# Memory's last step summed by TensorE, semaphores cleared one stage later, and the first transfers of local attention reordered

**Profiler page.** How to read it: one execution, slowest core, us unless ns; L and a number is a source line. 1 busy time by engine, 2 the same in 40 slices (tenths; PEclk the granted TensorE clock), 3 DMA queues, 4 the chain that set the end, 5 groups by cost and what they waited for, 6 DMA issues and landing times. The chain is left out here.

```text
span 1808.3 us, 34787 instructions; the slowest of 8 cores (1791.4 to 1808.3 us)
## 1 busy us (share of the span) xinstructions
PE 1515.7 (84%) x12554; PEld 1128.9 (62%) x12554; DVE 1258.9 (70%) x3191; ACT 1004.0 (56%) x2447; POOL 482.9 (27%) x650
## 2 busy tenths in 40 slices
PE   7898885789998798799996896799999966876767
PEld 4566673368787698577876884444444434766657
DVE  5755977578998565699985665288888826763854
ACT  4312421558887544488885442257777743852662
POOL 3335832144443000544430002100000014402410
PEclk8898986778999899899998998779999988987898
DMA  4100000021000100210001002422222102011000
GB/s 107 36 12 25 27 3 0 1 71 32 17 11 7 33 18 1 62 40 15 13 6 35 30 19 90 136 59 63 62 61 72 39 3 80 4 52 62 20 7 15
DMA packets 42859, 65.40 MB, mean 36 GB/s; under 512 B 8426, under 2 KB 26496, under 8 KB 41024
## 3 DMA queue, kind: packets, MB, share of 16 engines
q1 hardware_dynamic: 41472, 62.04, 11.9%
q0 software_dynamic: 288, 0.79, 0.1%
q10 hardware_dynamic: 928, 0.34, 0.1%
HBM read 51.78 MB, written 8.52 MB: 33 GB/s over the span
## 5 line engine op out<-in xcount | busy, mean ns | idle before, releaser
L2317 DVE TENSOR_REDUCE ah_mpart<-ah_ps_m 128x1 f32<-128x1024 f32 x192 | 228.2, 1217 | 54.3 <-PE ah_ps_m L2357 54.2
L2278 ACT ACTIVATE ah_pm<-ah_ps_s 128x512 f32<-128x512 f32 x384 | 204.6, 597 | 59.1 <-PE ah_ps_s L2375 54.4
L1403 POOL TENSOR_TENSOR wa_turned<-wa_by_cos,wa_by_sin 128x1024 f32<-128x1024 f32 x43 | 102.1, 2375 | 280.3 <-DVE wa_by_sin L1518 280.3
L2357 PE MATMUL ah_ps_m<-ah_k_st,ah_q_st 48*128 48x512 f32 x384 | 153.0, 477 | 27.6 <-DVE ah_mpart L2317 15.3
L1454 ACT ACTIVATE wa_pr<-wa_pr,wa_nmx 128x256 f32<-128x256 f32 x336 | 166.9, 509 | 6.8 <-DVE wa_nmx L1566 5.2
L2375 PEld LDWEIGHTS ah_ps_s<-ah_q_st,ah_k_st 50*128 50x128 f32 x512 | 81.4, 188 | 95.3 <-ACT ah_pm L2278 75.5
L2375 PE MATMUL ah_ps_s<-ah_q_st,ah_k_st 50*128 50x512 f32 (+1 forms) x512 | 135.7, 375 | 4.9 <-issue 2.6
L1395 POOL TENSOR_TENSOR wa_rn<-wa_ssm,consts 128x16 f32<-128x16 f32 x43 | 127.0, 2954 | 3.6
L1472 ACT ACTIVATE wa_pT<-wa_ps_p 128x512 f32<-128x512 f32 x168 | 92.5, 597 | 60.8 <-PE wa_ps_p L1674 60.6
L1560 DVE CUSTOM_DVE_ANT_0 wa_pr<-wa_ps_s,wa_mask 128x256 f32<-128x256 f32 x336 | 121.8, 419 | 4.9 <-PE wa_ps_s L1725 4.7
L1674 PE MATMUL wa_ps_p<-identity,wa_pr 128*128 128x128 f32 x672 | 103.7, 291 | 22.3 <-ACT wa_pr L1463 17.4
(11 more groups left out here) (297 smaller groups left out, 4456.1 us busy)
## 6 DMA issues: line engine op xcount, KB each, us to landing
lw_stage<-in_l_w_dram SPq DMA_DIRECT2D x36, 256.0 KB, 3.5
ah_k_st<-k_parts SPq DMA_DIRECT2D x32, 256.0 KB
lw_stage<-in_l_wqkv_dram SPq DMA_DIRECT2D x24, 256.0 KB, 3.2
wa_table_in<-in_l_table_all_dram SPq DMA_DIRECT2D x32, 128.0 KB
k_parts<-ai_parts SPq DMA_DIRECT2D x16, 256.0 KB
ah_k_st<-k_parts SPq DMA_DIRECT2D x32, 128.0 KB
ah_q_st<-q_parts SPq DMA_DIRECT2D x32, 96.0 KB
late<-inner SPq DMA_DIRECT2D x42, 63.5 KB
```

The costliest lines, as they stand in the source:

```text
L1403: nc.gpsimd.tensor_tensor(turned[:, :, :], by_cos[:, :, :], by_sin[:, :, :], ALU.add).then_inc(sum_done, 1)
L2278: nc.scalar.activation(pm[:, i % RING * COLS:(i % RING + 1) * COLS], ps_s[i % 3][:, :], ACT.Exp, scale=DF ** -0.5).then_inc(p_ready, 1)
L2317: nc.vector.reduce_max(mpart[:, u, i // 2, i % 2:i % 2 + 1], ps_m[i % 2][:, :, :].rearrange("p a k -> p (a k)"), AX_X).then_inc(max_done, 1)
L2357: mm = nc.tensor.matmul(ps_m[i // 2 % 2][:, i % 2, :], q_st[MAX_ROWS, u, t * P:(t + 1) * P].bitcast(F32R), k_st[MAX_ROWS, u, ch * COLS:(ch ...
```

**Timings so far.**

| what | value |
|---|---|
| median of 3 runs | 1796.58 us |
| profiled execution: its time, and the span of its slowest core | 1810.05 us, 1808.3 us |
| TensorE busy | 1515.7 us (84%) |
| VectorE busy | 1258.9 us (70%) |
| ScalarE busy | 1004.0 us (56%) |
| GpSimd busy | 482.9 us (27%) |
| `memory_out`, 263 to 291 us: granted clock at 263 to 267, 267 to 270, 273 to 276 us | 0.60, 1.00, 0.81 |
| last work of the stage before local attention ends, its own first work starts | 359.04 us, 359.89 us |
| first projection of q over, second tile's projection of v begins | 365.30 us, 370.77 us |

**Task.**

```python
def _L0_attn_ref(x, ...):              # called with layernorm(x)
    ...                                # q, k, v, gate, and the scan that gives Y
    Y = Y.transpose(1, 0, 2, 3).reshape(b, t, hs)
    out = Y @ out_w.T + out_b
    hres = x + out
    mu = jnp.mean(hres, axis=-1, keepdims=True)
    var = jnp.mean((hres - mu) ** 2, axis=-1, keepdims=True)
    return (hres - mu) / jnp.sqrt(var + 1e-05) * ln_g + ln_b

def _L1_ffn_ref(x, ...):               # two layers, and it is called twice
    for l in range(DEPTH):             # windowed attention, then a gated MLP
        h = shift_token(x)
        q, k, v = jnp.split(h @ wqkv[l], 3, axis=-1)
        q, k = l2norm(q) * qs, l2norm(k) * ksc
        q, k = rotary_xpos(q, k)       # by a table of cos and sin
        x = x + local_attention(q, k, v) @ wo[l]
        h = shift_token(x)             # half of each row comes from the token before
        ...                            # layernorm, w1, gelu gate, w2
    return x

x = x + 0.5 * ffn0(layernorm(x))
x = x + _L0_attn_ref(layernorm(x))
x = x + 0.5 * ffn0(layernorm(x))
x = x + 0.5 * _L1_ffn_ref(layernorm(x))
x = x + _L1_attn_ref(layernorm(x))
x = x + 0.5 * _L1_ffn_ref(layernorm(x))
```

**Change tried.**

`Sems.close` no longer clears or meets; it puts its semaphores on a list, and GpSimd clears the list at the beginning of its program in the next block. One clear and one meeting of all engines stand at the very end. In `memory_out` TensorE puts `z` into the accumulator by a product with the identity matrix, VectorE takes the statistics straight from the accumulator, and of each unit's two tiles one is scaled by ScalarE and added by GpSimd. In `window_attention` the first table is requested before the mask, each table and the mask have waits of their own, the first row of a shifted tile is requested ahead of the other rows, and `load.high` and `load.low` run one step of the pipeline later and last in it. In the diff, `Sems.clear_retired(nc)` at the head of GpSimd's program is added to every other stage too; that is left out below.

```diff
@@ -109,6 +109,7 @@
 
 
     phases = 0
+    retired = []
 
     def __init__(self, nc):
         self.nc, self.made = nc, []
@@ -120,8 +121,13 @@
         return s
 
     def close(self):
-        self.nc.clear_and_free_semaphores(self.made)
-        self.nc.all_engine_barrier()
+        Sems.retired += self.made
+
+    @staticmethod
+    def clear_retired(nc):
+        if Sems.retired:
+            nc.clear_and_free_semaphores(Sems.retired)
+        Sems.retired = []
 
 
 class LnBuffers:
@@ -251,6 +257,7 @@
 
             @block.gpsimd
             def _(pool):
+                Sems.clear_retired(nc)
 
                 if enter:
                     enter.clear()
...
@@ -998,28 +1007,49 @@
     with ExitStack() as c:
         sb = lambda name, shape, dt=F32: c.enter_context(nc.sbuf_tensor("mo_" + name, shape, dt))
         ln = LnBuffers(sb, "mo", g)
-        hres = sb("hres", [P, 3, g * D])
-        t2 = sb("t2", [P, 2, g, D])
+        gained = sb("gained", [P, 3, g, D])
+        scaled = sb("scaled", [P, 2, D])
         ps_o = c.enter_context(nc.psum_tensor("mo_po", [P, BANKS, g * D], F32))
         S = Sems(nc)
-        out_done, h_done, t2_done, x_done = (S(name) for name in ("out_done", "h_done", "t2_done", "x_done"))
+        out_done, gained_done, scaled_done, first_added, second_added = (
+            S(name) for name in ("out_done", "gained_done", "scaled_done", "first_added", "second_added"))
         s = LnSems(S)
+        x_tile = lambda n, j: x[:, (n * g + j) * D:(n * g + j + 1) * D]
         with nc.Block() as block:
 
             @block.gpsimd
             def _(pool):
-                pipeline(ng, 2, [(0, lambda n, p: ln_scale(nc, pool, ln, s, consts, n, p))])(pool)
+                Sems.clear_retired(nc)
+
+                def add_first(n, p):
+                    pool.wait_ge(scaled_done, n + 1)
+                    nc.gpsimd.tensor_tensor(x_tile(n, 0), x_tile(n, 0), scaled[:, p, :], ALU.add).then_inc(first_added, 1)
+
+                pipeline(ng, 2, [(0, lambda n, p: ln_scale(nc, pool, ln, s, consts, n, p)), (1, add_first)])(pool)
+
+            @block.scalar
+            def _(act):
+
+                def scale_first(n, p):
+                    act.wait_ge(s.rstd, n + 1)
+                    act.wait_ge(gained_done, n * g + 1)
+                    wait_reuse(act, first_added, n, 2)
+                    nc.scalar.activation(scaled[:, p, :], gained[:, n % 3, 0, :], ACT.Identity,
+                                         scale=ln.rstd[:, p, 0:1]).then_inc(scaled_done, 1)
+
+                pipeline(ng, 2, [(0, scale_first)])(act)
 
             @block.tensor
             def _(pe):
 
                 def out(n, p):
-                    wait_reuse(pe, h_done, n, BANKS)
+                    wait_reuse(pe, gained_done, n, BANKS, g)
                     for j in range(g):
+                        to = ps_o[:, n % BANKS, j * D:(j + 1) * D]
+                        nc.tensor.matmul(to, w.ident[:, :], z[:, n * g // G, n * g % G + j, :], start=True, stop=False)
                         for hf in range(2):
                             at = hf * B * T + (n * g + j) * P
-                            last = nc.tensor.matmul(ps_o[:, n % BANKS, j * D:(j + 1) * D], y[:, at:at + P],
-                                                    w.out_w[:, hf, :], start=(hf == 0), stop=(hf == 1))
+                            last = nc.tensor.matmul(to, y[:, at:at + P], w.out_w[:, hf, :], start=False, stop=(hf == 1))
                     last.then_inc(out_done, 1)
 
                 pipeline(ng, 2, [(0, out)])(pe)
@@ -1027,18 +1057,10 @@
             @block.vector
             def _(dve):
 
-                def add_out(n, p):
+                def stats(n, p):
                     dve.wait_ge(out_done, n + 1)
-                    wait_reuse(dve, t2_done, n, 3, g)
-                    nc.vector.tensor_tensor(hres[:, n % 3, :], ps_o[:, n % BANKS, :],
-                                            z[:, n * g // G, n * g % G:n * g % G + g, :].rearrange("p g d -> p (g d)"),
-                                            ALU.add).then_inc(h_done, 1)
-
-
-                def stats(n, p):
-                    dve.wait_ge(h_done, n + 1)
                     for j in range(g):
-                        nc.vector.bn_stats(ln.parts[:, p, j, :], hres[:, n % 3, j * D:(j + 1) * D]).then_inc(s.parts, 1)
+                        nc.vector.bn_stats(ln.parts[:, p, j, :], ps_o[:, n % BANKS, j * D:(j + 1) * D]).then_inc(s.parts, 1)
 
 
                 def aggregate(n, p):
@@ -1047,24 +1069,23 @@
                         nc.vector.bn_aggr(ln.mean_var[:, p, j, :], ln.parts[:, p, j, :]).then_inc(s.mean_var, 1)
 
 
-                def scale(n, p):
+                def gain(n, p):
                     dve.wait_ge(s.mean_var, n * g + g)
-                    wait_reuse(dve, x_done, n, 2, g)
+                    wait_reuse(dve, scaled_done, n, 3)
+                    wait_reuse(dve, second_added, n, 3)
                     for j in range(g):
-                        nc.vector.scalar_tensor_tensor(t2[:, p, j, :], hres[:, n % 3, j * D:(j + 1) * D],
+                        nc.vector.scalar_tensor_tensor(gained[:, n % 3, j, :], ps_o[:, n % BANKS, j * D:(j + 1) * D],
                                                        ln.mean_var[:, p, j, 0:1], w.rows[:, 1, :],
-                                                       ALU.subtract, ALU.mult).then_inc(t2_done, 1)
-
-
-                def add_ln(n, p):
+                                                       ALU.subtract, ALU.mult).then_inc(gained_done, 1)
+
+
+                def add_second(n, p):
                     dve.wait_ge(s.rstd, n + 1)
-                    dve.wait_ge(t2_done, n * g + g)
-                    for j in range(g):
-                        xs = x[:, (n * g + j) * D:(n * g + j + 1) * D]
-                        nc.vector.scalar_tensor_tensor(xs, t2[:, p, j, :], ln.rstd[:, p, j:j + 1], xs,
-                                                       ALU.mult, ALU.add).then_inc(x_done, 1)
-
-                pipeline(ng, 2, [(0, add_out), (1, scale), (0, stats), (1, add_ln), (0, aggregate)])(dve)
+                    dve.wait_ge(gained_done, n * g + g)
+                    nc.vector.scalar_tensor_tensor(x_tile(n, 1), gained[:, n % 3, 1, :], ln.rstd[:, p, 1:2], x_tile(n, 1),
+                                                   ALU.mult, ALU.add).then_inc(second_added, 1)
+
+                pipeline(ng, 2, [(0, stats), (1, add_second), (0, aggregate), (0, gain)])(dve)
 
         S.close()
 
@@ -1313,7 +1334,7 @@
         S = Sems(nc)
         load = W.mlp(S, layer, nt - 1)
         table_arrived = [S(f"table_in{i}") for i in range(3)]
-        loaded, cleared, table_ready = S("loaded"), S("cleared"), S("table_ready")
+        scales_in, mask_in, cleared, table_ready = S("scales_in"), S("mask_in"), S("cleared"), S("table_ready")
         h_turned, hT_high, hT_low = S("h_turned"), S("hT_high"), S("hT_low")
         q_done, k_done, v_done, v_ready = S("q_done"), S("k_done"), S("v_done"), S("v_ready")
@@ -1345,21 +1366,30 @@
                     sp.dma_start(table_in[:, n % 3, :], w["table"][:, first + n, :, :].rearrange("p c d -> p (c d)")).then_inc(
                         table_arrived[n % 3], 16)
 
-                for dst, src in ((scales[:, :], w["scales"][layer].rearrange("o c d -> o (c d)").to_broadcast([P, TABLE])),
-                                 (mask[:, :, :], masks)):
-                    sp.dma_start(dst, src).then_inc(loaded, 16)
-                for n in range(min(3, nt)):
+                sp.dma_start(scales[:, :], w["scales"][layer].rearrange("o c d -> o (c d)").to_broadcast([P, TABLE])).then_inc(
+                    scales_in, 16)
+                load_table(0)
+                sp.dma_start(mask[:, :, :], masks).then_inc(mask_in, 16)
+                for n in range(1, min(3, nt)):
                     load_table(n)
 
                 rows_of = inner[:, :].rearrange("p (s d) -> p s d", d=D)
                 to = late[:, :].rearrange("p (s d) -> p s d", d=P)
 
 
+                def shift_first_row(n):
+                    slot, arrived = first + n + 1, shifted[groups.of_tile[n - skip]]
+                    sp.dma_start(to[0:1, n - skip, :], rows_of[P - 1:P, slot - 1, P:D]).then_inc(arrived, 16)
+
+
                 def shift(n):
+                    if n == skip:
+                        shift_first_row(n)
                     sp.wait_ge(inner_done, n - skip + 1)
                     slot, arrived = first + n + 1, shifted[groups.of_tile[n - skip]]
                     sp.dma_start(to[1:P, n - skip, :], rows_of[0:P - 1, slot, P:D]).then_inc(arrived, 16)
-                    sp.dma_start(to[0:1, n - skip, :], rows_of[P - 1:P, slot - 1, P:D]).then_inc(arrived, 16)
+                    if n + 1 < nt:
+                        shift_first_row(n + 1)
 
                 for n in range(nt + L_LATE + 1):
                     if n < nt:
@@ -1371,12 +1401,13 @@
 
             @block.gpsimd
```

(13 more changed lines are left out.)

**Estimate beforehand.** Each place had its own limit: borders wholly on the path, `memory_out` VectorE then TensorE, local attention's start ScalarE's weight wait. 11 + 0.5 + 10 = 21 us off 1796.6, taken as 20: 1776.5 us, range 1768 to 1787.

**After the run.** Change in run time: -1.2%.

| | before | after |
|---|---|---|
| median, lowest to highest | 1798.53 us (1795.65 to 1807.69, 4 runs) | 1782.06 us (1779.89 to 1783.53, 4 runs) |
| ratio, 95% interval | | 0.9878 (0.984 to 0.9916) |
| profiled execution, slowest core's span | 1808.3 us | 1780.9 us |

The medians lie 16.5 us apart; by the ratio the change is worth 22 us of 1798.53 us, with an interval of 15 to 29 us. The forecast was 20 us less and 1776.5 us.

The account below looks back on a forecast made before the run.

Parts of the forecast that it names:

- The borders: Stage borders: no engine starts before a border is over; 22 closings lose the barrier at 0.5 us each, 11 us.
- GpSimd is seldom first: Stage borders: GpSimd clears semaphores inside the next stage, where it is seldom first; part of the 11 us.
- The memory's way out: `memory_out`: VectorE's limit passes to TensorE, 2.6 to 3.0 us a unit, first about 5; gives 0 to 1 us.
- Local attention: Four local attention starts: square follows projection, table ready near 366.2 us, VectorE about 2.5 us sooner each, 10 us.
- The early first rows: Shifted tiles in local attention: requesting first rows early is off the path.
- The way to a slower kernel: Weight parts held longer block the transfer queue, 0.4 us in each of 43 tiles; with TensorE's 6 us, 1799 us.
- TensorE's identity product: `memory_out`, in the slower case: the identity product costs 6 us more at TensorE's low clock.

**Why the prediction was nearly right.**

**Main cause.** Two parts make the kernel faster. Closing a stage without a clear and a meeting of all engines, alone, gave the ratio 0.9944 (0.992 to 0.9967), 10 us. The new order in local attention, alone, gave 0.993 (0.9904 to 0.9956), 12.6 us. Their sum, 23 us, is that of the whole change: 0.9878 (0.984 to 0.9916), 22 us, while the two medians, 1798.53 and 1782.06 us, are 16.5 us apart. The forecast was 20 us and 1776.5 us. That the sum came so near is in part luck, since the steps below miss in both directions.

**The borders: size nearly right, path wrong.** The forecast was 22 closings of 0.5 us, 11 us, all on the path. With the new closings alone the gaps between stages shrank by 9.2 us in sum (32.4 to 23.2 us), and the kernel by 10. In the whole change they shrank by 11.2 us (to 21.2): with the meeting alone put back they were 28.7 us, so the meeting is 7.5 us of it; 2.9 are the earlier request for a first row in local attention (29.5 us with the new local attention alone), and 0.8 the clears made late. The step that failed is that all 22 are on the path because no engine may start before a border is over. The MLP's first product comes 7.6 to 8.0 us after the last shifted tile is requested, before the change, and 7.6 to 7.75 us after it, although 1.4 to 1.8 us less lies between that request and the stage's own first request. What was saved at those four borders came back as longer waits behind them; with the closings alone the same distance was 7.7 to 8.5 us.

**GpSimd is seldom first: wrong where it mattered.** The forecast let GpSimd clear inside the next stage at no cost, since it is seldom the first that the others wait for. The semaphores retired come to 3 to 7 separate ranges ahead of an MLP (52 range clears in the whole kernel instead of 38), and clearing them takes 0.7 to 1.3 us. Behind them stands the memset that VectorE waits for. From the end of the block before, VectorE started after 1.20 to 1.92 us, where it had been 1.30 to 1.41 us with the whole closing in that time, so the late clear costs about what the closing did at two of these four borders, and 0.4 to 0.5 us more at the other two. The other wait is a load of 8 KB, which landed 3.5 to 4.2 us after its request instead of 1.9 to 2.35, since it was now requested 1.3 us instead of 3 us behind a transfer of 127 rows that runs on one DMA engine for 3 us. With those rows cut into 112 and 15 the load landed after 1.6 to 2.8 us and the first products came 1.7 us sooner in sum; the kernel's ratio was 0.9892, no better than the change's 0.9878. With GpSimd's memset also put ahead of its clear the first products came after 5.71, 4.96, 5.07 and 5.07 us instead of 6.51, 6.55, 6.51 and 6.43. The two waits together hid 5.2 us.

**The memory's way out: mechanism right, size a little low.** It was forecast that TensorE becomes the limit, at 2.6 to 3.0 us a unit after a first one of 5 us, and that the stage gives back 0 to 1 us. A unit takes 2.59 us where it took 2.97, the first 5.5 us, and the stage went from 29.07 to 27.45 us, 1.6 us less, as the median over the cores; between cores with the same clock at the start it is 1.3 to 1.7 us. The term that was mis-sized is the time of a matmul instruction, put at 0.22 to 0.25 us from rows in which TensorE waited part of the time and had a clock of 0.81; it took 0.216 us at 1.00. This part was read from the traces and not run by itself, and 1.6 us are less than the intervals can show.

**Local attention: the right wait, in two stages too small.** The forecast was that VectorE starts 2.5 us sooner in each of four stages since ScalarE no longer stands before the first weight part, 10 us. With this part alone the starts came 2.4, 2.0, 4.1 and 3.3 us sooner, 11.9 us. The mis-sized term is the second half: all four were priced by the first stage's rows, but the two later stages have fewer tiles and bring two and three weight parts in a step, so in the slowest core ScalarE waited 6.9 and 6.3 us there and converted two and three parts (1.3 and 2.0 us) before the square. That the weight step had to go is shown by putting it back alone: the four starts lost 12.0 us and the ratio went to 0.9941. How much the table's earlier place adds once the weight step is gone was not run. The early first rows were forecast to be off the path, and that step failed too: with the old closings they brought the MLP's first product 0.5 to 0.9 us nearer to the last tile's request in each of four stages, 2.8 us, of which the new closings took back 2.1.

**The way to a slower kernel: there, but small.** Weight parts a step later were to block the transfer queue and cost 0.4 us in each of 43 tiles, 17 us. From the first rotation to the last shifted tile's request the four stages took 659.5 us in sum before and 662.0 us after. In the two other kernels that have the weight parts early it was 658.3 us both times, in the four others that have them late 660.2 to 665.0 us. So a few us of the 17.0 that the starts won in the whole change are lost again in the tiles; which wait takes them was not looked for. TensorE's identity product, feared to cost 6 us at the low clock, had that clock for the first unit or so only.

**What to carry to other kernels.**

A meeting of all engines that only guards a clean-up costs its whole length, 0.33 us at the border measured, and can go where another meeting stands beside it: here each block still ends in one, and SyncE, ScalarE and TensorE began the first local attention at 349.70, 349.71 and 349.75 us. But look at each border for what the next stage waits for first, since a transfer begun before the border takes as long as ever, and the clean-up now stands ahead of somebody's first instruction. On an in-order engine, a wait for something that nobody needs yet is paid by all steps behind it: put it last in the step. When two waits end within a microsecond of each other, taking one away shows little (1.7 us of 5.2 here), and both must go.

**What the runs showed of the hardware.**

- A transfer of 127 rows of 512 bytes used one DMA engine: a packet every 24 ns, a share of 5.9% of sixteen engines. A load requested 1.3 us later landed only after it (3.5 to 4.2 us behind its request, with the rows cut 1.6 to 2.8 us): in the last MLP fifteen of its sixteen counts had arrived by 1730.31 us, and the sixteenth came at 1732.12 us, behind the last of the 127 packets at 1731.61 us. The Trainium skill, page "DMA: Bandwidth & Descriptors", section "Queues, rings and completion order", has each engine take its descriptors in ring order; the landings agree.
- `memory_out` began at a granted clock of 0.50 on some cores and of 1.00 on others in one and the same execution. Its first unit of 12 matmul instructions took 5.5 us at 0.50 and 2.87 us at 1.00, and each later one 2.59 us.
- Before the change the unit took 2.97 us on all eight cores, although two of them had a clock of 0.81 in the middle of the stage and the others 1.00: VectorE was the limit, and the clock made no difference to the unit. What brings the 0.81 about is not shown.
- Semaphores retired late came to more ranges, 52 in the kernel instead of 38. Ahead of the four MLPs 4, 3, 6 and 7 ranges took 0.88, 0.71, 1.17 and 1.33 us.
